# A second image's key-value sums move to the convolution's PSUM bank, the head mask to GpSimd, and filler products ahead of early convolution parts are left out

**Trace summary.** One profiled execution on the slowest core, in us unless ns is written; L12 is line 12 of the kernel. 1 busy time (PEld: TensorE's weight loads), 2 busy tenths in 40 slices (PEclk: granted clock), 3 DMA queues, 4 the chain that ended last, 5 costly groups with the idle time before them and its releaser, 6 DMA issues.

```text
span 368.5 us, 8019 instructions; the slowest of 8 cores (365.5 to 368.5 us)
## 1 busy us (share of the span) xinstructions
PE 336.2 (91%) x2689; PEld 264.3 (72%) x2689; DVE 291.1 (79%) x866; ACT 254.1 (69%) x549; POOL 239.8 (65%) x307
## 2 busy tenths in 40 slices
PE   7596998998998999989899997999999799998895
PEld 2463777885886777767788885888777578786752
DVE  6378477653689899998898898988788877879795
ACT  1278458634787888868888876788888588875342
POOL 9145123002278998887799977669988688897151
PEclk9758899999999999999999999999999999999999
DMA  7998300000000000000000000004000000400017
GB/s 197 224 172 182 87 2 3 2 4 2 2 1 3 0 3 1 2 0 0 4 0 3 0 3 1 2 0 133 0 3 1 3 0 0 133 1 2 0 41 222
DMA packets 3443, 13.22 MB, mean 36 GB/s; under 512 B 1244, under 2 KB 1948, under 8 KB 2716
## 3 DMA queue, kind: packets, MB, share of 16 engines
q1 hardware_dynamic: 3404, 12.72, 14.3%
HBM read 7.91 MB, written 4.82 MB: 35 GB/s over the span
## 4 chain that ended last, share of the span: by engine, by line
PE 59%; DVE 13%; POOL 10%; issue 8%; ACT 5%; DMA 2%; SPq 1%; DVEq 0%; POOLq 0%; ACTq 0%
PE p_ch L629 4%; PE p_out L846 4%; PE p_hid L748 3%; PE p_out L798 3%; PE p_hid L749 3%; PE p_hid L750 3%; PE p_out L750 3%; PE p_out L748 3%; PE p_out L749 3%; PE p_tok L770 3%; PE p_qkv L748 2%; PE p_root L702 2%; PE p_qkv L750 2%; PE p_qkv L749 2%; DMA b<-in_fc_b 2%
## 5 line engine op out<-in xcount | busy, mean ns | idle before, releaser
L518 POOL TENSOR_TENSOR hid_lo<-hid,hid_hi 128x512 fp32r<-128x512 f32 (+1 forms) x49 | 61.8, 1279 | 1.6 <-ACT hid_hi L1359 1.5
L1352 ACT ACTIVATE hid<-p_hid,b 128x512 f32<-128x512 f32 (+1 forms) x75 | 51.1, 682 | 16.8 <-PE p_hid L750 14.5
L1345 ACT ACTIVATE first<-p_qkv 128x192 f32<-128x192 f32 x98 | 32.1, 327 | 28.3 <-PE p_qkv L750 27.1
L1359 ACT CAST hid_hi<-hid 128x512 fp32r<-128x512 f32 (+1 forms) x75 | 46.4, 620 | 3.7 <-PE p_out L750 2.4
L1498 POOL TENSOR_TENSOR xn_lo<-xn,xn_hi 96x512 fp32r<-96x512 f32 (+1 forms) x25 | 31.3, 1254 | 20.0 <-ACT xn_hi L1329 19.7
L1489 POOL TENSOR_TENSOR ln_r<-ln_ve,pool_k 128x4 f32<-128x4 f32 (+1 forms) x25 | 24.9, 995 | 19.3 <-DVE ln_ve L1069 18.3
L748 PE MATMUL p_hid<-xn_lo,w_hi 128*128 128x512 f32 (+1 forms) x75 | 32.7, 436 | 0.0
L629 PE MATMUL p_ch<-idle 128*128 128x512 bf16 x89 | 30.3, 454 | 1.2 <-DVE idle L955 1.2
L748 PE MATMUL p_qkv<-w_qkv_lo,xn_hi 128*128 128x288 f32 x98 | 31.3, 319 | 0.1
L1085 DVE TENSOR_REDUCE ss<-first 128x32 f32<-128x384 f32 x49 | 26.8, 546 | 5.7 <-ACT first L1346 5.5
L1346 ACT COPY first<-p_qkv 128x192 f32<-128x192 f32 x98 | 31.1, 317 | 0.0
(11 more groups left out here) (214 smaller groups left out, 975.7 us busy)
## 6 DMA issues: line engine op xcount, KB each, us to landing
x<-in_x SPq DMA_DIRECT2D x3, 1176.0 KB, 20.3
shared<-in_circ SPq DMA_DIRECT2D x2, 1176.0 KB
out<-x SPq DMA_DIRECT2D x2, 1176.0 KB, 6.3
out<-x SPq DMA_DIRECT2D x1, 1104.0 KB, 4.8
x<-in_x SPq DMA_DIRECT2D x3, 336.0 KB, 4.4
out<-x SPq DMA_DIRECT2D x5, 192.0 KB, 3.3
hid<-in_fc_w SPq DMA_DIRECT2D x2, 144.0 KB, 5.4
const<-in_consts SPq DMA_DIRECT2D x1, 208.0 KB, 4.5
```

The costliest lines, as they stand in the source:

```text
L518: ops.tensor_tensor(hid_lo[:, m, w], hid[:, m, w], hid_hi[:, m, w].bitcast(F32), ALU.subtract).then_inc(s_hid_lo[m], 1)
L1345: nc.scalar.activation(sqr[:, k, :], src[0:TOK, 0:2 * C], ACT.Square, scale=ROOT_SCALE)
L1352: nc.scalar.activation(hid[:, m, 0:width(n)], p_hid[:, 0:width(n)], ACT.Silu, bias=b_1[:, m:m + 1]).then_inc(s_silu, 1)
L1359: nc.scalar.copy(hid_hi[:, m, 0:width(n)], hid[:, m, 0:width(n)]).then_inc(s_hid_hi, 1)
```

**Timings so far.**

| | us |
|---|---|
| median of 3 runs | 373.53 (372.58 to 376.38) |
| the profiled execution | 371.01 |
| its span on the slowest core | 368.5 (cores 365.5 to 368.5) |

**Computes.**

```python
x = x + _L0_conv_ref(_gn(x), ...)      # per channel: circular convolution over the 56 rows
x = x + _L1_conv_ref(_gn(x), ...)      # one attention block over the 3136 pixels of each image
...
def _L1_conv_ref(x, qkv_w, proj_w, proj_b, ln_g, ln_b, fc1_w, fc1_b, fc2_w, fc2_b):
    xs = x as (B, 3136, 96)
    xn = layer_norm(xs) * ln_g + ln_b
    mid = silu(xn @ fc1_w + fc1_b) @ fc2_w + fc2_b
    q, k, v = heads of xs @ qkv_w          # 8 heads of 12
    q, k = q / |q|, k / |k|
    attn = einsum('bhld,bhle->bhde', k, v)  # summed over ALL tokens of an image, per head
    o = 0.5 * v + 1/pi * einsum('bhld,bhde->bhle', q, attn)
    o = o / |o| + mid
    return (o @ proj_w + proj_b) as (B, 96, 56, 56)
```

**Patch.**

- The step table of idle products loses its entry for convolution parts, so the 12 parts of the first group and the last two parts of the opening no longer have three 128x512 products on zeros ahead of them. The two idle products ahead of the 4 late parts stay. The one-column product at the head of each of the 24 parts goes.
- The second image's sum of a straddling tile is written to `p_conv`, in turn with the convolution's steps there; `a_acc` has a place for each of two images. `to_tokens` waits only for the addition that reads `p_a`.
- The head mask is applied by GpSimd at the start of a later slot for the first three images, and by VectorE for the last.
- `fold_queries` goes ahead of `to_channels`; in the slots in which TensorE's `attend` stands early, VectorE's additions go earlier too; the transposes back of the last image move up by one gap.

```diff
--- before.py
+++ after.py
@@ -212,7 +212,7 @@
 
 
 KEEP_FIRST, KEEP_LAST, KEEP_LATE = 16, 6, 2
-KEEP = dict(mean=4, var=3, fwd=1, conv=3, back=4)
+KEEP = dict(mean=4, var=3, fwd=1, back=4)
 
 
 def kept(steps):
@@ -273,11 +273,13 @@
     (quads(["back"], 2), 22, 2),
     (stats("mid", 2), 23, 2),
     (gn_steps("mid", 2), 40, 1),
-    (quads(["back"], 3), 44, 3),
-    (stats("mid", 3), 45, 3),
+    (quads(["back"], 3), 43, 3),
+    (stats("mid", 3), 44, 3),
     (gn_steps("mid", 3), 64, 1),
 ]
-PLACED = sorted(((first + every * i, step) for steps, first, every in PARTS for i, step in enumerate(steps)),
+
+SUMS_PLACE = [(len(FILL_GAPS) * (n + LAG_A) + FILL_GAPS.index(7) + 0.5, ("sums", n)) for n in range(NT) if len(images_of(n)) > 1]
+PLACED = sorted([(first + every * i, step) for steps, first, every in PARTS for i, step in enumerate(steps)] + SUMS_PLACE,
                 key=lambda x: x[0])
 OPENING = opening()
 CONV_ORDER = OPENING + [step for _, step in PLACED]
@@ -352,7 +354,7 @@
         xn = sb_padded("xn", [XN_RING, TILE])
         xn_hi, xn_lo = sb_padded("xn_hi", [SPLIT_RING, TILE], F32R), sb_padded("xn_lo", [SPLIT_RING, TILE], F32R)
         k_hat = sb("k_hat", [TOK, CH * C])
-        a_acc = sb("a_acc", [C, C])
+        a_acc = sb("a_acc", [C, 2, C])
         a_bd = sb("a_bd", [C, C])
         w_qa = sb_padded("w_qa", [2, C])
         hid = sb("hid", [128, HM, TILE])
@@ -558,7 +560,7 @@
 
         bank_of, last_in_bank = {}, {}
         latest = {}
-        uses = [step for step in CONV_ORDER if step[0] in ("mean", "var", "fwd", "conv", "back")]
+        uses = [step for step in CONV_ORDER if step[0] in ("mean", "var", "fwd", "conv", "back", "sums")]
         for number, step in enumerate(uses):
             banks = EARLY_BANKS if is_early(step) else LATE_BANKS
             chosen = banks[number % len(banks)]
@@ -576,6 +578,8 @@
                 return s_fwd_out, quad_count(step[1], step[2])
             if kind == "conv":
                 return s_conv_out, part_count(step[1], step[2])
+            if kind == "sums":
+                return s_acc, sums_before(step[1] + 1)
             return s_back_out, quad_count(step[1], step[2])
 
         block = ctx.enter_context(nc.Block())
@@ -694,8 +698,6 @@
                 N, n_ch = WP * len(CONV_GROUPS[g]), CONV_CH
                 if not is_early(("conv", g, p)):
                     keep_clock(dst, KEEP_LATE)
-
-                pe.matmul(dst[0:C, 0:1], ident[0:C, 0:C], ident[0:C, 0:1], start=True, stop=True)
                 for k in range(n_ch):
                     c = n_ch * p + k
                     for r in COLUMNS:
@@ -727,7 +729,9 @@
                             pe.wait_ge(done_by, steps)
                     pe.wait_ge(s_xs, n + 1)
                     wait(pe, s_norm, n)
-                    wait(pe, s_acc, sums_before(n - LAG_A))
+
+                    in_slot_before = n - 1 - LAG_A
+                    wait(pe, s_acc, sums_before(in_slot_before) + (in_slot_before >= 0))
                     for i in ends(n - LAG_FOLD - 1):
                         pe.wait_ge(s_wqa, i + 1)
                     for k in range(chunk_count(n)):
@@ -764,10 +768,14 @@
                     pe.wait_ge(s_khat, n + 1)
                     wait(pe, s_norm, done(n + 1 + LAG_A))
                     for number, (i, _, _) in enumerate(images_of(n)):
-                        wait(pe, s_acc, sums_before(n) + number)
+                        if number == 0:
+                            wait(pe, s_acc, sums_before(n))
+                            dst = p_a
+                        else:
+                            dst = bank_for(("sums", n))[0:C, 0:C]
                         parts = rows_of(n, i)
                         for k, low, high in parts:
-                            mm = pe.matmul(p_a, k_hat[low:high, C * k:C * k + C], kv[low:high, n % 2, k, C:2 * C],
+                            mm = pe.matmul(dst, k_hat[low:high, C * k:C * k + C], kv[low:high, n % 2, k, C:2 * C],
                                            start=(k == parts[0][0]), stop=(k == parts[-1][0]))
                         mm.then_inc(s_a, 1)
 
@@ -888,8 +896,8 @@
                 fc1(s - LAG_QKV, 1)
                 qkv(s - LAG_QKV, 3)
                 fill(5, 6)
+                fold_queries(s - LAG_FOLD)
                 to_channels(s)
-                fold_queries(s - LAG_FOLD)
                 for n in queried(s):
                     query(n)
                 fill(7)
@@ -1129,18 +1137,22 @@
             def accumulate(n):
 
                 if due(n):
-                    for number, (i, _, _) in enumerate(images_of(n), start=sums_before(n)):
-                        dve.wait_ge(s_a, number + 1)
-                        wait(dve, s_acc, number)
+                    for number, (i, _, _) in enumerate(images_of(n)):
+                        dve.wait_ge(s_a, sums_before(n) + number + 1)
+                        wait(dve, s_acc, sums_before(n) + number)
+                        acc = a_acc[:, i % 2, :]
+                        src = bank_of["sums", n][0:C, 0:C] if number else p_a
                         if n == first_tile(i):
-                            wait(dve, s_abd, i)
-                            dve.tensor_copy(a_acc[:], p_a).then_inc(s_acc, 1)
+                            wait(dve, s_abd, i - 1)
+                            dve.tensor_copy(acc, src).then_inc(s_acc, 1)
                         else:
-                            dve.tensor_tensor(a_acc[:], p_a, a_acc[:], ALU.add).then_inc(s_acc, 1)
-                        if n == last_tile(i):
-                            dve.wait_ge(s_acc, number + 1)
-                            wait(dve, s_wqa_mm, i)
-                            dve.tensor_tensor(a_bd[:], a_acc[:], head_mask, ALU.mult).then_inc(s_abd, 1)
+                            dve.tensor_tensor(acc, src, acc, ALU.add).then_inc(s_acc, 1)
+
+            def last_heads():
+
+                dve.wait_ge(s_acc, sums_before(NT))
+                dve.wait_ge(s_wqa_mm, B - 1)
+                dve.tensor_tensor(a_bd[:], a_acc[:, (B - 1) % 2, :], head_mask, ALU.mult).then_inc(s_abd, 1)
 
             def mix(n):
 
@@ -1199,10 +1211,13 @@
                 for n in queried(s):
                     mix(n)
                 fill(7, 8)
+                if not queried(s - 1):
+                    accumulate(s - LAG_A)
                 for n in queried(s):
                     mix_sums(n)
                 roots(s - LAG_QKV, (0,))
-                accumulate(s - LAG_A)
+                if queried(s - 1):
+                    accumulate(s - LAG_A)
                 fill(9)
                 roots(s - LAG_QKV, (1,))
                 fill(10)
@@ -1242,6 +1257,7 @@
             lower_hidden(dve, nc.vector, last, 0)
             mix(qa_1)
             accumulate(last)
+            last_heads()
             mix_sums(qa_1)
             lower_hidden(dve, nc.vector, last, 2)
 
@@ -1543,6 +1559,14 @@
                     nc.gpsimd.tensor_tensor(by_head(chunks(v_q[:, n % VQ_RING, chunk_cols(n)])), by_head(kv[:, n % 2, 0:chunk_count(n), C:2 * C]),
                                             to_heads(s_q[:, head_cols(n)]), ALU.mult).then_inc(s_vq, 1)
 
+            def heads_of(n):
+
+                for i in ends(n):
+                    if i < B - 1:
+                        pool.wait_ge(s_acc, sums_before(n) + 1)
+                        wait(pool, s_wqa_mm, i)
+                        nc.gpsimd.tensor_tensor(a_bd[:], a_acc[:, i % 2, :], head_mask, ALU.mult).then_inc(s_abd, 1)
+
             for step in OPENING:
                 conv_step(step)
             for s in range(NT):
@@ -1552,6 +1576,7 @@
                             conv_step(step)
 
                 token_rstd(s)
+                heads_of(s - LAG_FOLD)
                 fill(0, 1, 2)
                 for n in queried(s - 1):
                     mix_scale(pool, nc.gpsimd, n, s_ohat)
```

**Estimate beforehand.** TensorE was taken to set the pace in the slots except at straddling tiles, with VectorE, ScalarE and input limiting the opening's gain. 373.5 - 6 - 3.5 = 364 us; predicted 364.5 us, range 360.5 to 369.5.

**After the run.** New time over old: 0.9859, so faster.

The changed kernel takes 367.71 us (median; 366.17 us at the lowest) against 374.95 us (372.58 us at the lowest) of the kernel before. Each median holds a disturbed run, which the ratio leaves out. The ratio is 0.9859 with a 95% interval of 0.9814 to 0.9905: 1.4% faster, where 2.4% was forecast (364.5 us against 373.5 us).

What follows compares the result with a forecast made beforehand.

Steps and rivals of the forecast that it cites:

- The slots: At tiles straddling two images, nearly all of 6.1 us of TensorE waits (3.8 and 2.3 us) go; counted as 6 us.
- small terms: In the slots, other limits take about 1 us back; earlier additions and fold return about as much in the first slots.
- The opening: Removing about 10 us of filler ahead of 12 convolution parts gains an estimated 3.5 us; most does not come back.
- the clock should hold: Without filler TensorE's clock stays at 1.00, as in a stretch where TensorE is busy for 83%.
- The strongest rival: Opening without filler falls to half clock: 12 us added, slots' 6 us gained, 379.5 us; slower by over 1% given 0.04.

Runs made afterwards that it cites:

- the slots' part alone: The changed kernel with the idle and one-column products ahead of the opening's convolution parts put back; ratio 0.9854 to the kernel before, median 366.77 us.
- the opening's part alone: The kernel before with only the idle and one-column products ahead of the convolution's parts taken out; ratio 1.0040, median 372.69 us beside 371.68 us.

**Why the prediction was wrong on the size and right on the slots.**

**The main cause.** The change gains 5.9 us in the slots and nothing in the opening, because TensorE's clock falls to its lower level there once the filler is gone. With the slots' part alone the kernel ran at 0.9854 of the time before, with both parts at 0.9859, with the opening's part alone at 1.0040.

**The slots: right.** The prediction took 6.1 us of waits at the three tiles that straddle two images and counted 6 us. From the first tile to the last the kernel took 236.9 us before and 231.0 us after, in the mean of the cores. Both waits are gone from the trace, 3.8 us of the second sum for the first addition and 2.3 us of the next transposes for the second one. The prediction's small terms, about 1 us taken back and about as much returned, hold as well: on the slowest cores a new wait of 1.1 us stands beside other waits of TensorE in the slots that fell from 4.3 to 3.3 us. With the mask product put back on VectorE, 1.8 us of the 5.8 us that the slots' part gave by itself were lost again: two thirds of the gain come from the second bank, the looser wait and the order, which no run separates, and one third from the mask's move. The prediction named the mask only as what stands ahead of the second addition; it did not see that VectorE's delay reaches TensorE by another way, a late addition of the projection and a late start of the next product, worth 1.57 us at one tile. The price of the mask was contention with GpSimd: the same product took 0.32 us in one place and 2.46 us in another, and in the kernel before it took 1.47, 2.45 and 2.43 us at the three straddling tiles. On the slowest cores of these two kernels each of the eight mask products on VectorE ended 0.11 to 0.18 us behind the end of a GpSimd operation that ran beside it. The Trainium skill, GPSIMD Engine Reference, section "Specifications", says that GpSimd's SBUF interfaces are shared with VectorE and contend with VectorE's instructions that have two SBUF inputs. The trace agrees: the mask product has two such inputs and ended with GpSimd's operations, while of the 24 additions of the kernel before, one of whose inputs lies in PSUM, none took over 0.254 us, though each of them ran beside a GpSimd operation.

**The opening: wrong, and the step that failed is "the clock should hold".** The prediction counted 3.5 us there (its sum comes to 364.0 us, half a microsecond under the 364.5 us that it gives), and the measured opening, from the convolution's first product to the first tile, went from 45.30 us to 45.70 us in the mean. The argument was a stretch of 14 us in the slots in which the clock is 1.00 with TensorE busy for 83%. It did not carry over to the opening, and in the run with the opening's part alone it did not hold in the slots either: on four of eight cores the clock fell at such a tile. In the changed kernel the slowest core's TensorE was busy for 1.27 of 3 us in 49 to 52 us, waiting for VectorE's statistics and first normalised columns, and the granted clock was 1.00 in that stretch and 0.54 in the next three microseconds. It stayed at 0.50 until 76 us, TensorE busy almost without a gap from 61 us on. A convolution part took 1.75 us instead of 1.04, and four transposes 0.85 us instead of 0.5. Ten microseconds of idle products went out and slower real ones came in. The clock was also low for longer at the start of the convolution: over 40 to 52 us it was 0.77 or 0.78 on all eight cores, where it was 0.99 or 1.00. With three idle products kept ahead of the first seven parts it was 0.96 to 1.00 there; what this earlier loss costs by itself no run shows. The strongest rival that the prediction named was this fall of the clock, with 12 us added for it; it left out that the filler's saving pays for the loss, so it overstated the time by far: the opening's part alone cost 0.4%, and in the profiled execution half of that lay in the slots.

**The size of the opening's gain, where the clock holds, was nearly right.** With one or two idle products ahead of each part instead of three, five of the 16 cores of the two executions kept the clock at 1.00 over 52 to 70 us, and their opening took 42.3 to 42.8 us, 2.5 to 3.0 us less than before. So VectorE, ScalarE and the input do not hold all of it back. With no idle product at all no core kept the clock, so the 3.5 us were never put to the test as they stand. With two, the whole kernel ran at 0.9793 of the time before (364.7 us), about what was predicted for the change as made.

**Where the clock falls is not one place.** I thought at first that the hole in 49 to 52.6 us decides. With the filler kept ahead of the first seven parts, the hole was closed, and the clock fell all the same behind shorter waits in 51 to 56 us; that opening took 46.4 us. The filler in the later parts is needed as well. The Trainium skill, "TensorE: Matmul & The Clock Gate", section "What's actually happening", says that the throttled state is the default and that activity releases it, so idle products are work as far as the clock goes. The trace agrees: with three of them ahead of each part the clock was 1.00 on all eight cores in 52 to 70 us, with none about 0.50 on all eight.

**The tail: not foreseen.** From the last tile to the end, four of the eight cores took 45.7 to 45.9 us, as before, and the other four 47.3 to 47.6 us. The four slow ones show a clock of 0.91 in 325 to 345 us, the others 1.00; no core showed it before. That is 0.8 us in the mean. The fall stands in six of eight cores with the slots' part alone and in none with the opening's part alone, nor in the kernel with the slots' part and the mask on VectorE. In all, it stands on 22 of the 40 cores of the five kernels that have the slots' part with the mask on GpSimd, and on none of the 24 cores of the other three. Just ahead of the fall TensorE is idle for 0.86 us and 0.32 us, behind the last image's mask product, but the same two waits stand in the kernel before and on the cores whose clock held. What in the slots' part leads to the fall stays open; putting the mask back on VectorE took it away, but that moved much else too, and there is one profiled execution of each kernel.

The account closes: 5.93 us from the slots, less 0.78 us ahead of the first tile (half of it a later start of the convolution, which scatters with the input's arrival) and 0.76 us in the tail, makes 4.4 us; the mean span fell from 366.9 to 362.5 us.

**What to carry to other kernels.**

Before idle products are taken out, look at what TensorE waits for behind them: where the waits are long enough, the clock falls, and what falls with it is every real product until the clock comes back. The amount is worth tuning, not only its presence: the opening took 45.3 us with three a part, 43.7 with two, 45.1 with one and 45.7 with none. A sum that has to be read out before the next may start in the same bank was worth a second bank here, where the reader's queue was long, and a small VectorE product with both inputs in SBUF was better moved to GpSimd, as GpSimd was busy at that moment.

**What the runs showed of the hardware.**

- After it fell, the clock did not come back with the first busy stretch: in the changed kernel TensorE was busy for 14 of 14 us in 61 to 75 us at 0.50.
- The cores of one execution can part: with one idle product a part two cores ran the opening in 42.3 us, at 1.00 in 52 to 70 us, and another, at 0.53 in 52 to 70 us, in 47.3 us, from the same instructions.
- With the opening's part alone, two cores of one execution were busy for 1.61 and 1.62 of 3 us at the same straddling tile; on the first the clock then fell to 0.50 for some 3 us, on the second it stayed at 1.00.
- A 96x96 product of VectorE with both inputs in SBUF took 0.32 us when it began 0.14 us before the end of one GpSimd operation and 0.10 us before the start of the next two, and 2.46 us when it began 0.17 us after the start of such a pair: it then ended 0.11 us behind the second of the pair.
